# Graph convolutions of a four-layer network: mixing one step late, from rounded high and low parts

**Profiler page.** The page is one execution under the profiler, slowest core; times in us unless marked ns, Lnnn a source line. Parts: engine busy times, 40 slices in busy tenths (PEclk is TensorE's granted clock), DMA queues, the critical chain, the costliest instruction groups (busy, mean ns, idle before and its releaser), DMA issues.

```text
span 369.5 us, 7604 instructions; the slowest of 8 cores (367.5 to 369.6 us)
## 1 busy us (share of the span) xinstructions
PE 343.3 (93%) x2496; PEld 296.1 (80%) x2496; DVE 268.7 (73%) x1074; ACT 218.0 (59%) x722; POOL 175.6 (48%) x250
## 2 busy tenths in 40 slices
PE   1798899999899999999999999999999997999985
PEld 1587688887788899898989988998988776888864
DVE  3738666889877887767666766777773496769994
ACT  3455876998543454645654433555444389959871
POOL 2131377586842547544554441476622207526562
PEclk9999989999999999999999999999999999999999
DMA  7962014220200044040018022005002000000101
GB/s 179 215 152 67 1 45 127 66 67 4 66 0 2 1 72 101 0 128 3 2 33 137 3 69 62 1 3 106 2 0 64 1 3 1 2 24 21 45 24 64
DMA packets 13078, 18.11 MB, mean 49 GB/s; under 512 B 880, under 2 KB 13040, under 8 KB 13040
## 3 DMA queue, kind: packets, MB, share of 16 engines
q1 hardware_dynamic: 12896, 17.44, 19.4%
q10 hardware_dynamic: 144, 0.20, 0.2%
HBM read 16.06 MB, written 1.57 MB: 48 GB/s over the span
## 4 chain that ended last, share of the span: by engine, by line
PE 74%; ACT 10%; DVE 9%; issue 2%; DMA 2%; POOL 1%; SPq 0%; POOLq 0%; DVEq 0%
PE bank L338 17%; PE bank L340 16%; PE bank L339 16%; ACT probs L722 6%; PE bank L594 5%; PE bank L472 4%; PE bank L609 4%; PE bank L607 4%; DVE probs L1079 3%; DMA weights<-weight 2%; PE bank L486 2%; PE bank L585 2%; PE bank L451 2%; DVE row_abs L1089 2%; ACT probsT L731 1%
## 5 line engine op out<-in xcount | busy, mean ns | idle before, releaser
L338 PE MATMUL bank<-weights_high,odd_high 128*128 128x384 f32 x240 | 91.0, 379 | 0.0
L339 PE MATMUL bank<-weights_low,odd_high 128*128 128x384 f32 x240 | 80.4, 335 | 0.0
L722 ACT ACTIVATE probs<-probs,neg_row_max 128x128 f32<-128x128 f32 x192 | 74.7, 399 | 6.0 <-DVE row_abs L1089 6.0
L946 POOL TENSOR_TENSOR probs<-probs,inv_kept 128x512 f32<-128x512 f32 x44 | 45.6, 1063 | 62.7 <-DVE inv_kept L1097 62.6
L340 PE MATMUL bank<-weights_high,odd_high 128*128 128x384 f32 x216 | 72.7, 336 | 0.0
L338 PEld LDWEIGHTS bank<-weights_high,odd_high 128*128 128x128 f32 x240 | 45.3, 189 | 3.2 <-issue 0.2
L339 PEld LDWEIGHTS bank<-weights_low,odd_high 128*128 128x128 f32 x240 | 45.3, 189 | 3.0
L1079 DVE CUSTOM_DVE_ANT_0 probs<-adj,bank 128x128 f32<-128x128 f32 x192 | 43.3, 281 | 3.5 <-PE bank L451 3.5
L340 PEld LDWEIGHTS bank<-weights_high,odd_high 128*128 128x128 f32 x216 | 40.5, 188 | 0.0
L1208 DVE TENSOR_TENSOR qT<-bank,vectors 128x384 f32<-128x384 f32 x48 | 26.6, 554 | 18.1 <-PE bank L340 18.1
L822 ACT ACTIVATE probsT<-bank,o_sum 128x384 f32<-128x384 f32 x24 | 13.9, 581 | 40.4 <-DVE bank L1256 40.4
(11 more groups left out here) (107 smaller groups left out, 825.9 us busy)
## 6 DMA issues: line engine op xcount, KB each, us to landing
weights<-weight SPq DMA_DIRECT2D x17, 576.0 KB, 4.7
vectors<-vector SPq DMA_DIRECT2D x19, 192.0 KB, 8.3
x<-x_in SPq DMA_DIRECT2D x8, 192.0 KB, 8.1
y_out<-x SPq DMA_DIRECT2D x8, 192.0 KB, 2.0
adj<-adj_in SPq DMA_DIRECT2D x2, 256.0 KB, 11.2
consts<-consts_in ACTq DMA_DIRECT2D x1, 192.0 KB, 3.3
```

Source lines behind the costliest of these rows:

```text
L338: pe.matmul(to, left_high, right_high, start=c == 0, stop=False)
L339: pe.matmul(to, left_high, right_low, start=False, stop=False)
L722: ins = act.activation(probs[:, a % 2, h], probs[:, a % 2, h], ACT.Exp, scale=-1.0, bias=neg_row_max[:, a % 2, h:h + 1], accum_out=row_sum ...
L946: pool.tensor_tensor(probs[:, a % 2, at], probs[:, a % 2, at], inv_kept[:, a % 2, at].unsqueeze(2).to_broadcast([128, PER_CHUNK, NODES]), ...
```

**Timings so far.**

| | before |
|---|---|
| median of 3 runs (lowest to highest) | 372.11 us (371.82 to 372.26) |
| the profiled execution's own time | 371.52 us |
| span of the slowest core in it | 369.6 us (core 3; all cores 367.5 to 369.6) |
| mean granted clock of TensorE, by core | 0.995 to 1.000 |
| busy share: PE, VectorE, ScalarE, GpSimd | 93%, 73%, 59%, 48% |
| mixing, L607 and L609, busy | 19.4 us each |
| chain that ended last: PE, ScalarE, VectorE | 74%, 10%, 9% |

**Computes.**

```python
u = jnp.einsum('bid,bjd->bij', h, h) / temper
a = jax.nn.softmax(u, axis=-1)
delta = a * adjacency_matrix
attn = delta / (jnp.sum(delta, axis=-1, keepdims=True) + 1e-10)
hl = h @ wl.T + b_l
hs = h @ ws.T + b_s
hr = h @ wr.T + b_r
diag_a = jnp.diagonal(attn, axis1=1, axis2=2)
ctx = (jnp.einsum('bij,bjd->bid', attn * upper, hl) + diag_a[..., None] * hs
       + jnp.einsum('bij,bjd->bid', attn * lower, hr))
mean = ctx.mean(-1, keepdims=True)
var = ctx.var(-1, keepdims=True)
o = (ctx - mean) / jnp.sqrt(var + LN_EPS) * g + beta
return jax.nn.relu(o)
```

**Patch.** Mixing of graph c is done in step c + 1, after the left projection. Its operands (left rows, right rows, both triangles) are each rounded on ScalarE into a high part, and the low part is a subtraction on GpSimd (rows) or VectorE (triangles); three products for each side take the place of one f32 product. The triangles are cut by one VectorE instruction on 256 columns instead of two on 128. The attention matrix is transposed after the own projection, into a bank of its own; the features are transposed a step earlier. VectorE keeps the own rows and adds the residual after the triangles' low parts. The late attention's layer norms move one step later, and the buffers of values go from 6 to 3.

```diff
-VALUES = 6
+VALUES = 3
...
-            if FIRST_LATE - GRAPHS < u <= FIRST_LATE:
-                return u - 1
+            if FIRST_LATE - GRAPHS + 2 <= u < FIRST_LATE:
+                return u - 2
...
 def mix(c):
...
-                pe.wait_ge(attnT_kept, c + 1)
-                pe.wait_ge(left_kept, c + 1)
-                pe.matmul(mixed_at(c), attn_leftT[:], left[:], start=True, stop=False)
-                pe.wait_ge(right_kept, c + 1)
-                pe.matmul(mixed_at(c), attn_rightT[:], right[:], start=False, stop=True).then_inc(mix_made, 1)
+                for side, (high, low, split) in enumerate(((left_high, left_low, left_split),
+                                                           (right_high, right_low, right_split))):
+                    pe.wait_ge(split, c + 1)
+                    pe.wait_ge(sides_split, c + 1)
+                    pe.matmul(mixed_at(c), sides_high[:, side], high, start=side == 0, stop=False)
+                    pe.matmul(mixed_at(c), sides_high[:, side], low, start=False, stop=False)
+                    mm = pe.matmul(mixed_at(c), sides_low[:, side], high, start=False, stop=side == 1)
+                mm.then_inc(mix_made, 1)
...
 def convolution_step(c):          # TensorE
                 if c > 0:
                     project_left(c)
-                transpose_attn(c)
-                if c == 0:
+                    mix(c - 1)
+                    project_right(c)
+                    project_own(c)
+                else:
                     project_own(c)
                     project_out(GRAPHS - 1)
+                transpose_attn(c)
                 if last:
                     project_k(2, 0)
-                elif c > 0:
-                    transpose_g(c + 1)
-                if last_but_one:
+                    mix(c)
+                elif last_but_one:
                     transpose_h(2, 0)
                     transpose_h(2, 1)
-                if c > 0:
-                    project_right(c)
+                else:
+                    transpose_g(c + 2)
                 if not last:
                     gram(c + 1)
-                if c > 0:
-                    project_own(c)
-                mix(c)
                 if last:
                     project_k(2, 1)
                     project_k(2, 2)
...
+            def round_left(c):        # ScalarE; round_right is its like
+                act.wait_ge(left_kept, c + 1)
+                if c > 0:
+                    act.wait_ge(mix_made, c)
+                act.copy(left_high, left).then_inc(left_rounded, 1)
...
+            def round_sides(c):
...
+                act.copy(flat(sides_high), flat(sides)).then_inc(sides_rounded, 1)
...
+            def split_left(c):        # GpSimd; split_right is its like
+                pool.wait_ge(left_rounded, c + 1)
+                pool.tensor_tensor(left_low, left, left_high.bitcast(F32), ALU.subtract).then_inc(left_split, 1)
...
+                dve.tensor_tensor(sides[:], attnT_at(c).unsqueeze(1).to_broadcast([128, 2, NODES]), consts[:, 1:3],
+                                  ALU.mult).then_inc(attnT_kept, 1)
...
+            def split_sides(c):       # VectorE
+                dve.wait_ge(sides_rounded, c + 1)
+                dve.tensor_tensor(flat(sides_low), flat(sides), flat(sides_high).bitcast(F32), ALU.subtract
+                                  ).then_inc(sides_split, 1)
...
 def convolution_step(u, c):       # VectorE, after the change
+                keep_left(c)
                 if c > 0:
                     mix_own(c - 1)
                     find_out_mean(c - 1)
+                keep_right(c)
...
                 if c > 0:
                     centre(c - 1)
+                    scale(c - 1)
                 split_attn(c)
                 if c + 2 == CONVS:
                     split_hT(2, 0)
                     split_hT(2, 1)
-                if c + 1 < CONVS:
+                if not last:
+                    conv_max(c + 1)
+                split_sides(c)
+                keep_own(c)
+                if c > 0:
+                    keep_convolved(c - 1)
+                if not last:
                     weigh_with_adj(c + 1)
...
                 if c + 2 == CONVS:
                     split_hT(2, 2)
```

More of the change, by code:

```diff
@@ L114, in build @@
         out_squares, in_squares = (probsT[:, m].rearrange("p g n -> p (g n)")[:, 0:FEATURES] for m in range(2))
-        e_adj, attn_leftT, attn_rightT, on_diagonal = (
-            sb(name, [128, NODES]) for name in ("e_adj", "attn_leftT", "attn_rightT", "on_diagonal"))
+        left_high, left_low, right_high, right_low = (
+            sb(name, [128, FEATURES], F32R)[:, :] for name in ("left_high", "left_low", "right_high", "right_low"))
+        e_adj, on_diagonal = (sb(name, [128, NODES]) for name in ("e_adj", "on_diagonal"))
+        sides = sb("sides", [128, 2, NODES])
+        sides_high, sides_low = (sb(name, [128, 2, NODES], F32R) for name in ("sides_high", "sides_low"))
         neg_max, neg_max_scaled, e_sum, e_adj_sum, denom = (
@@ L127, in build @@
         left_bank, right_bank, gT_bank, u_bank, own_bank, mix_bank = bank[0:6]
-        u_at, attnT_at = u_bank[:, 0:NODES], u_bank[:, NODES:2 * NODES]
+        u_at = u_bank[:, 0:NODES]
         consts_loaded, half_set = (sem(s) for s in ("consts_loaded", "half_set"))
@@ L155, in build @@
             sem(s) for s in ("left_made", "left_kept", "right_made", "right_kept", "own_made", "own_kept"))
+        left_rounded, left_split, right_rounded, right_split, sides_rounded, sides_split = (
+            sem(s) for s in ("left_rounded", "left_split", "right_rounded", "right_split", "sides_rounded",
+                             "sides_split"))
         e_adj_done, denom_done, diag_done, attnT_made, attnT_kept, mix_made, mix_kept = (
@@ L167, in build @@
         LAST = 2 * GRAPHS - 1
+        LAST_NORMALISED = 4 * GRAPHS - 1
         def headsT_at(a, m):
@@ L235, in probsT_bank, with attnT_at @@
             return bank_of(a // GRAPHS, "t", a % GRAPHS, m)
+        def attnT_at(c):
+            return (headsT_bank if c < CONVS - 2 else gT_bank)[:, 0:NODES]
         def mixed_at(c):
@@ L572, in transpose_attn @@
                 pe.wait_ge(e_adj_done, c + 1)
-                pe.transpose(attnT_at, e_adj[:], ident).then_inc(attnT_made, 1)
+                if c > 0:
+                    pe.wait_ge(attnT_kept, c)
+                if c == CONVS - 2:
+                    pe.wait_ge(gT_rounded, CONVS)
+                pe.transpose(attnT_at(c), e_adj[:], ident).then_inc(attnT_made, 1)
             def transpose_g(c):
@@ L589, in gram @@
                 pe.wait_ge(gT_kept, c + 1)
-                if c > 0:
-                    pe.wait_ge(attnT_kept, c)
                 for k in range(CHUNKS):
@@ L752, in start_attention @@
                 else:
-                    square_x(FIRST_LATE)
-                    normalise_of_step(FIRST_LATE)
+                    square_x(LAST_NORMALISED)
+                    normalise(LAST_NORMALISED, GRAPHS - 1)
                     exponentials(a0, 0)
@@ L808, in keep_gT, with round_right @@
                 act.wait_ge(gT_made, c + 1)
+                if c > 1:
+                    act.wait_ge(own_made, c - 1)
                 act.copy(flat(gT[:, c % 2]), gT_bank[:, 0:FEATURES]).then_inc(gT_kept, 1)
                 act.copy(flat(gT_high[:, c % 2]), gT_bank[:, 0:FEATURES]).then_inc(gT_rounded, 1)
+            def round_left(c):
[3 more added lines that the diff above has]
+                act.copy(left_high, left).then_inc(left_rounded, 1)
+            def round_right(c):
+                act.wait_ge(right_kept, c + 1)
+                if c > 0:
+                    act.wait_ge(mix_made, c)
+                act.copy(right_high, right).then_inc(right_rounded, 1)
+            def round_sides(c):
+                act.wait_ge(attnT_kept, c + 1)
+                if c > 0:
+                    act.wait_ge(mix_made, c)
+                act.copy(flat(sides_high), flat(sides)).then_inc(sides_rounded, 1)
             def conv_exponentials(c):
@@ L823, in square_out, with square_x_in_step, square_x @@
                                scale=-float(FEATURES), accum_out=o_squares[:, c % 2:c % 2 + 1]).then_inc(o_squared, 1)
-            def square_x(u):
+            def square_x_in_step(u):
                 r = normalised_in_step(u)
-                if r is None or not by_squares(r):
-                    return
+                if r is not None and by_squares(r):
+                    square_x(r)
+            def square_x(r):
                 b = r % GRAPHS
@@ L839, in convolution_step @@
             def convolution_step(u, c):
+                last = c + 1 == CONVS
+                if not last:
+                    keep_gT(c + 1)
+                square_x_in_step(u)
+                normalise_of_step(u - 1)
+                round_left(c)
                 if c > 0:
                     square_out(c - 1)
-                if c + 1 < CONVS:
```

(69 more changed lines are left out.)

**Forecast.** TensorE was taken to set the time while the convolutions run: 372.1 - 5.8 (cheaper products) + 2.5 (late queries) + 0.8 (last mixings) = 369.6 us, or 369.2 us if an early wait of 0.8 us vanishes; range 366.2 to 373.4.

**After the run.** Change in run time: +3.3%.

| | before | after |
|---|---|---|
| median of 4 runs (lowest to highest) | 371.99 us (371.82 to 372.26) | 384.58 us (381.93 to 385.50) |
| ratio | | 1.0331, 95% interval 1.0292 to 1.0371: slower |
| the profiled execution's own time | 371.52 us | 385.50 us |
| span by core, fastest and slowest | 367.5 and 369.6 us | 377.4 and 383.6 us |
| mean granted clock by core | 0.995 to 1.000 | 0.987 to 0.995 |

One run of one experiment (triangles_early) took 401.45 us with four cores at mean clocks of 0.82 to 0.87, where its three other runs have 0.99 to 1.00 and 373.85 to 375.15 us, and is left out of that experiment's time.

What follows compares the result with a forecast made beforehand.

Steps and rivals of the forecast that it cites:

- TensorE's saving of 0.24 us a graph: Mixing: six rounded products take about 1.06 us instead of 1.30 us for two f32 ones, 5.8 us less over 24.
- a wait of 0.8 us in an early step: Early convolution step: this wait may vanish, taking the forecast from 369.6 to 369.2 us.
- So steady steps should stay free of waits, tightly: Convolution steps: VectorE, ScalarE and GpSimd stay below TensorE's step, and late mixing gives the splits enough time.
- the parts' own chain of 1.9 us against 2.4 us of cover: Triangles: their splits need about 1.9 us, and mixing one step late gives them 2.4 us.
- The price of one part: Convolution steps: VectorE's added subtraction of 256 columns estimated at 0.35 us, from 1.88 us for three of 512.
- The way to the other side: VectorE's chain through mean, deviation, scaling, triangles lags TensorE's step 0.3 us in 24 steps; end costs 4 us: 377 us; slower 0.21.
- The end: Last convolution steps: about 2.5 us of idle TensorE before the late queries plus about 0.8 us for the last mixings.
- The late queries' transposes and products: Last step but one: transposes of h come after all projections; nearly 4 us against 1.3 us cover, about 2.5 us idle.
- the mixings that wait for a residual: Last mixings: they share one bank and wait for a residual VectorE now adds later, about 0.8 us more.

Runs made afterwards that it cites:

- triangles_early: The changed kernel with the attention matrix transposed right after the left projection and the triangles cut, rounded and split before scaling: 373.98 us, ratio 1.0074.

**Why the prediction was wrong.**

The forecast was 369.2 us, faster; the change measured 384.58 us against 371.99 us, ratio 1.0331 (1.0292 to 1.0371), slower.

**The main cause.** The rounded parts put work into the in-order queues of GpSimd, ScalarE and VectorE, and there it delays the inverse deviation, then scaling, then the cut of the triangles that the next mixing needs: scaling waited 0.6 us for GpSimd over all convolutions before and 13.7 us after (core 1). GpSimd's two subtractions of 1.01 us a step are the largest share: with all parts made but none used, and mixing from plain f32, the kernel took 384.26 us; with these two left out as well, 375.13 us; with no parts at all, in the same late order, 370.13 us. So of 14.1 us, 9.1 went with GpSimd's subtractions and 5.0 with the copies and the subtraction on the other two engines (the kernel before took 371.1 to 371.7 us beside these runs). The position of the cut behind scaling is the other condition: with all the same work but the triangles made ahead of scaling, the kernel took 373.98 us, about 10 us less. The two act on the same chain, so their sizes overlap and are not to be added. Late mixing by itself costs nothing that shows: 370.13 us is 0.4% less than the kernel before.

**TensorE's saving of 0.24 us a graph: right as a price, but kept only where no wait came.** Steps without a listed wait took 6.90 to 7.11 us instead of 7.19 (core 1); the seven steps from 154 to 205 us took 7.30 on average, where they had taken 7.22. The other small saving that was expected, a wait of 0.8 us in an early step, did go: the kernel before had 0.83 us there, the changed one none.

**"So steady steps should stay free of waits, tightly": wrong, and this is the step that failed.** It rested on busy time summed over a stretch (41, 29 and 27 us of 60) and on the parts' own chain of 1.9 us against 2.4 us of cover. The 1.9 us were well sized: in the step with the longest early wait 1.8 us went by from VectorE's first read of the transposed matrix to mixing. But that sum started at the transposed attention matrix, as if VectorE were free then. VectorE cuts it behind scaling, scaling waits for GpSimd, and GpSimd's deviation for what stands before it: in that step the matrix was transposed at 140.66 us and VectorE turned to it at 143.80. The changed kernel's TensorE waited for the triangles' low parts 12 times on each of the eight cores, 8.7 to 11.1 us in all, 5.6 us of it in the first four of these waits (0.58, 1.24, 1.43 and 2.33 us on core 1, within 0.03 us the same on the others). For them the stretch used for the sum, 180 to 240 us, does not speak: in the early steps the moments and reciprocals of the layer norm, the matrix's low parts and the rows' parts fall together, and GpSimd was busy for 12.55 of the 14 us from 138 to 152 us, with no listed wait over 0.20 us once it had begun. The price of one part was too low as well: VectorE's subtraction was put at 0.35 us and took 0.54 on average (core 1).

**The way to the other side: the right mechanism, too small.** It named VectorE's round through mean, deviation, scaling and triangles, with 0.3 us in each of 24 steps. The middle steps that waited did so by 0.2 to 0.36 us; those at either end by 0.58 to 3.5 us. With a chance of 0.21 and 377 us, it was the case that came, 7.6 us beyond its time. It did not name GpSimd's subtractions, which stood ahead of the deviation.

**The end: 3.3 us expected, 3.2 measured on core 4, in part by luck.** The late queries' transposes and products waited 0.95 and 0.99 us (2.5 expected), the mixings that wait for a residual 0.65 and 0.61 us (0.8 expected; 1.16 and 0.61 on core 1): one term was too large, the other too small. In the kernel that mixed late without parts the first two were 0.3 and 0.7 us and the residual's were gone, so the parts' load is in these as well, and the order alone was worth about 1 us, not 3.3.

**The clock was left out.** On core 1 the granted clock was 1.00 while TensorE waited 2.33 us, and then 0.75, 0.50 (the 1.2 GHz level) and 0.89 in the next three stretches of 2 us: about 1.7 us of time lost. The other seven cores of this run show the same dip behind that wait. The Trainium skill, page "TensorE: Matmul & The Clock Gate", Part 1, has it that the throttled state is the default and activity releases it; the trace agrees, at 0.50 behind the idle stretch and 1.00 again from 152 us, after TensorE had been busy. A wait of that length does not always bring it: in the kernel with the parts made but not used, core 1 waited 2.28 us in the same step and its clock stayed at 1.00. Core 4 had a second dip, behind a wait of 3.50 us: its mean clock of 0.987 is 5.0 us of its 383.6, against 1.8 us of 369.6 on the slowest core before. Together this accounts for most of the difference, not all: on core 1, 11.6 us more waits of TensorE in the convolutions (12.4 against 0.8), less the 5.8 us saved, and 1.7 us of clock make 7.5 of the 9.5 us by which its span grew. The rest is not assigned; waits under 0.2 us are not listed.

**The slowest core.** ScalarE now asks for the next matrix in mid-step, and GpSimd frees its buffer later: the load was issued at about 255.8 us on core 1, with rounding due at about 259.4, where before it was issued at 248.5 with rounding at 256.0. ScalarE waited for it 0.4 to 3.1 us, and the cores with the longest waits (3.1, 2.2, 1.9 us) had the longest spans (383.6, 382.2, 381.1 us). Rounding the matrix at the end of the step brought the spans together at 382.9 to 384.3 us, but did not shorten the time (387.42 us). So this wait spreads the cores; that it costs the metric by itself is not shown.

**What to carry to other kernels.**

Work that is moved off the busiest engine must be placed in the other engines' queues, not only summed: follow the chain from one use of a buffer to the next through each in-order queue, with what stands before each link, and do it for the fullest step, not for the mean one. When an engine's round becomes longer than the busiest engine's step, faster products buy nothing. Make loop-carried operands ahead of whatever waits for another engine: here that one order was worth about 10 us.

**What the runs showed of the hardware.**

VectorE's little `denom` instruction, one column with both inputs in SBUF, took 0.14 us when GpSimd was idle and 0.71 us beside a GpSimd subtraction, ending as that one ended (146.61 + 0.71 and 146.29 + 1.03, core 1, after):

```profile
146.29 1.03 POOL L1006 TENSOR_TENSOR odd_high<-qT,odd_high 128x384 fp32r<-128x384 f32 x1
...
146.61 0.71 DVE L1306 SCALAR_TENSOR_TENSOR denom<-e_sum,e_adj_sum 128x1 f32<-128x1 f32 x1
```

Its mean over the convolutions rose from 184 to 378 ns, about 4.5 us of VectorE over 23 records. The Trainium skill, page "SBUF — State Buffer", section "Who interferes with whom" and its port table, says that VectorE shares a pair of ports with GpSimd, that the pair is an exclusive lock, and that an instruction of VectorE with two SBUF inputs contends with one of GpSimd that reads SBUF. The two records agree. This is a rival to the queues for part of the loss, and the runs settle it only in part. In the kernel with the parts made but not used, leaving out GpSimd's two subtractions kept `denom` as slow as it was (406 against 398 ns, core 1), while the time fell by 9.1 us, so `denom` is not what those 9.1 us bought. But VectorE's next instruction, `denom_eps`, fell from 358 to 218 ns and the triangles' low part from 574 to 462 ns, some 5.8 us of VectorE over 23 steps; how much of the 9.1 us came that way and how much by GpSimd's queue is not told apart.

An f32 product and a rounded one of 384 columns add 0.65 and 0.17 to 0.18 us to the chain. The late order with f32 mixing shortened the step from 7.19 to 7.11 us without taking any work from TensorE; why was not tried.
